# Eight input normalizations of an attention network moved from VectorE to ScalarE, their bias made by GpSimd

## The chip, the cores and the metric

One Trainium2 chip, one of its cores. The metric is the device time of one execution, in microseconds (us). TensorE does the matmuls, VectorE, ScalarE and GpSimd (POOL) the elementwise work, SyncE issues DMAs. Each engine runs its own instructions in order; engines wait for each other through semaphores.

## The reference

Four rounds of cross attention and a feed-forward layer on x of 4 x 512 x 128 floats, each on a normalized input and added to x. The kernel counts them as eight layers: 0, 2 and 6 are attention of 16 heads over 77 context rows, 1 a mixture of 16 experts, 3 a mixture of 8 experts with one expert per row, 4 a local attention, 5 attention and experts, 7 gated experts.

```
def _layernorm(x, axis=-1, eps=1e-05):
    m = jnp.mean(x, axis=axis, keepdims=True)
    v = jnp.var(x, axis=axis, keepdims=True)
    return (x - m) / jnp.sqrt(v + eps)
...
    x = x + _L0_xcond_ref(_layernorm(x, axis=-1), ctx_1024, ctx_1024, condB_tau[:, None], fside_BxS2_0, ...)
    x = x + _L0_ffn_ref(_layernorm(x, axis=-1), L0_ffn_router_w, L0_ffn_router_b, ...)
...
        scores = jnp.einsum('bhqd,bhkd->bhqk', q, k)
        scores = scores * tau[:, :, None, None] + delta[:, None, None, :]
        scores = scores / jnp.sqrt(jnp.asarray(DK, scores.dtype))
        p_attn = jax.nn.softmax(scores, axis=-1)
        x = jnp.einsum('bhqk,bhkd->bhqd', p_attn, v)
```

## The kernel before, in words

The work is cut into units (layer L, batch b); a batch is 512 rows, that is 4 tiles of 128 rows on the 128 partitions. X holds the residual, XN the normalized rows, XT the turned ones. Units run one after the other; each engine's program walks through the same units and steps.

An attention unit has 8 steps p, a pair of heads each. TensorE makes the scores of a pair (lines 568 and 570, four passes, into one of two wide PSUM slots), two pairs ahead; ScalarE takes the exponential (line 1715) and so empties the slot; after every second step TensorE sums the values of four heads (line 590). So score pair p+2 waits for exponential p. Between these steps the engines prepare the next units, at steps that the table PLACES gives as (TensorE, VectorE, ScalarE): the maxima of the next unit's scores (M0 to M3: matmuls at line 549, reductions on VectorE at 1116), turning and placing them (MT: 557, then ScalarE at 1705 and 1706), the projection of queries two units ahead (Q), and the statistics, the normalization and the turn ("stats", "norm", "front"; a + marks those of an attention unit ahead) of an input three units ahead, or of the next layer. SORTED_PLACES does the same for layer 3, whose inputs of batches 0 to 2 are prepared within layer 2. VectorE also finishes the unit before: it joins the heads (1137, 1138), divides (1143 to 1145) at the step that EPILOGUE gives, and adds the output to X (1151).

A normalization goes over three engines. VectorE makes mean and variance (lines 1018 and 1021); POOL adds epsilon (2023) and takes the power -1/2 (2025); VectorE subtracts the mean and multiplies, four instructions of 128x128 (line 1029). Then TensorE turns the rows (505) and ScalarE copies them out (1684). For attention layers POOL adds the output bias to X (2030) once the normalization has read it. Mean, variance and root have two buffers, by the number n of the normalization in the order of the program. In layer 3 POOL's stream also holds the scatter of the rows to their experts (1979), right behind the root of (3,2).

Of the kernel before, what the change touches and what calls it, by code (L numbers as in the profile page):

```python
# [36 lines left out]
PLACES = {  # L37
    0: {"M0": (0, 0, 0), "M1": (1, 0, 0), "M2": (2, 2, 0), "M3": (3, 3, 0), "MT": (5, 3, 7),
        "front": (1, 0, 3), "R": (2, 4, 5), "CT": (7, 6, 7), "Q": (2, 2, 3), "stats+": (0, 6, 0),
        "norm+": (0, 7, 0), "front+": (2, 0, 3), "stats": (1, 0, 0), "norm": (0, 1, 0)},  # L40
    1: {"front": (3, 0, 4), "R": (6, 6, 7), "CT": (11, 9, 11), "M0": (0, 0, 0), "M1": (2, 2, 0),
        "M2": (4, 3, 0), "M3": (8, 6, 2), "MT": (9, 6, 13), "Q": (4, 5, 5), "stats+": (0, 12, 0),
        "norm+": (0, 14, 0), "front+": (0, 0, 2), "stats": (0, 0, 0), "norm": (0, 1, 0)},
    2: {"M0": (0, 0, 0), "M1": (1, 1, 0), "M2": (2, 2, 0), "M3": (5, 5, 2), "MT": (7, 5, 7),
        "front": (1, 0, 2), "R": (2, 3, 3), "CT": (7, 6, 7), "Q": (2, 3, 3), "stats+": (2, 7, 2),
        "norm+": (0, 7, 0), "front+": (0, 0, 1), "stats": (0, 0, 0), "norm": (0, 1, 0)},
    5: {"front": (0, 0, 1), "R": (5, 5, 5), "CT": (7, 6, 7), "M0": (0, 0, 0), "M1": (1, 0, 0),
        "M2": (2, 1, 0), "M3": (4, 3, 1), "MT": (4, 3, 6), "Q": (2, 3, 3), "stats+": (0, 3, 0),
        "norm+": (0, 7, 0), "front+": (0, 0, 2)},
    6: {"M0": (0, 0, 0), "M1": (1, 1, 0), "M2": (2, 2, 0), "M3": (3, 3, 0), "MT": (6, 3, 7),  # L50
        "front": (2, 0, 3), "R": (3, 4, 4), "CT": (7, 6, 7), "Q": (2, 2, 3), "stats+": (0, 6, 0),
        "norm+": (0, 7, 0), "front+": (1, 0, 2), "stats": (0, 0, 0), "norm": (0, 1, 0)},
    7: {"front": (1, 1, 3), "R": (1, 3, 3), "CT": (7, 6, 8), "stats": (0, 0, 0), "norm": (0, 2, 0)},
}


SORTED_PLACES = {
    2: {("stats", 0): (0, 1, 0), ("norm", 0): (0, 3, 0), ("front", 0): (4, 0, 5)},
    3: {("stats", 1): (0, 0, 0), ("norm", 1): (0, 1, 0), ("front", 1): (2, 0, 2), ("R", 0): (3, 3, 4),
        ("rank", 0): (5, 0, 0), ("slots", 0): (0, 5, 0), ("stats", 2): (0, 7, 0), ("norm", 2): (0, 7, 0)},  # L60
}


# [97 lines left out]
def build(nc, A, out):  # L161
    with ExitStack() as ctx:
        def sb(name, shape, dt=F32):
            return ctx.enter_context(nc.sbuf_tensor("s_" + name, shape, dt))

        def sem(name):
            return ctx.enter_context(nc.semaphore(name))
# [262 lines left out]
        for L, b in units:  # L430
# [11 lines left out]
                      if stage == "stats"]  # L442
            if LAYERS[L] == MHA:
                norms.append(("ln2", L, b))
        n_in = {x[1:]: i + 1 for i, x in enumerate(x for x in norms if x[0] == "in")}

        QD = [nc.dram_tensor(f"q_parts{u}", (P, 3, SQ), BF16, kind="Internal").ap() for u in range(2, len(attn_units))]

# [35 lines left out]
        def _(pe):  # L484
# [15 lines left out]
            def turn(job, src, ready, value):  # L500

                pe.wait_ge(ready, value)
                k = start(job, SMALL)
                for i in range(TPB):
                    mm = pe.transpose(PS[:, k, 128 * i:128 * i + 128], src[:, i, :], ident)  # L505
                finish(job, mm)

            def front(L, b):
                turn(("T", L, b), XN[:, TPB * b:TPB * b + TPB, :], s_xn, n_in[L, b])


            def keys(a):
# [476 lines left out]
        def _(dve):  # L989
# [54 lines left out]
            def front_apply(L, b):  # L1044
                norm_apply("in", L, b, tiles(X, b), tiles(XN, b))
# [538 lines left out]
            def stage_of(stage, L, b):  # L1584
                if stage == "stats":
                    front_stats(L, b)
                elif stage == "norm":
                    front_apply(L, b)
                elif stage == "front":
                    pass  # L1590
                elif stage == "rank":
# [81 lines left out]
        def _(act):  # L1673
# [11 lines left out]

            def front(L, b):
                move(("T", L, b), XT[:, b, :], lambda k: PS[:, k, :])

            def make_q(L, b):

# [179 lines left out]
                turn_combine(L, 0)  # L1870

            def stage_of(stage, L, b):
                if stage == "front":
                    move(("T2" if LAYERS[L] == MHA else "T", L, b), XT[:, b, :], lambda k: PS[:, k, :])
                elif stage == "R" and LAYERS[L] == SORTED:
                    sorted_exps(L, b)
                elif stage == "Q":
                    make_q(L, b)
                elif stage == "MT":
                    place_max(L, b)  # L1880
                elif stage == "R":
# [45 lines left out]
        def _(pool):  # L1927
# [63 lines left out]
            for n, (which, L, b) in enumerate(norms):  # L1991
# [245 lines left out]
```

## Time and profile before

| | |
|---|---|
| median of 3 runs | 1062.26 us (1060.49 to 1066.59) |
| the profiled execution's own time | 1073.43 us |
| its span, first to last instruction | 1071.6 us |
| busy: TensorE, VectorE, ScalarE, POOL | 832.8, 638.6, 364.0, 144.6 us |
| granted TensorE clock, mean | 0.880 |
| VectorE's normalizations into XN from X (line 1029) | 128, 35.8 us |

Busy times are sums over the span. An engine's idle time matters only where another one waits for what comes after it. The profile also names what ended a wait; a wait for several things is put down to the one that came last.

### The profile page before, as it was taken

What the parts mean: (1) busy time and instruction counts of PE and PEld (TensorE: products, weight loads), DVE (VectorE), ACT (ScalarE), POOL (GpSimd) and SP (SyncE); (2) the same over time, 40 slices, a digit from 0 to 9 for tenths busy, and PEclk for the clock granted to TensorE, in tenths of its full rate; (3) what the DMA queues carried; (4) which work ended last, traced back from release to release, by engine and by line L of the source; (5) the groups of instructions that cost most, each with busy time, mean ns of one, the idle gap of its engine ahead of it and who ended that gap; (6) DMA issues with size and microseconds to landing.
All of it is one profiled execution on the core that took longest, in us unless ns stands there. A gap on an engine that the chain in (4) does not pass through costs nothing.

```text
span 1071.6 us, 12863 instructions
## 1 busy us (share of the span) xinstructions
PE 832.8 (78%) x4274; PEld 513.7 (48%) x4274; DVE 638.6 (60%) x2093; ACT 364.0 (34%) x496; POOL 144.6 (13%) x193
## 2 busy tenths in 40 slices
PE   2577899999998998883847474466886677789998
PEld 1123367777775652332636352364664323345554
DVE  6656755444643445754414456877776767667764
ACT  2455634343432346540201120012232366432331
POOL 3010000001000003004051316520010100000000
PEclk9589999999999999875968757686998899789999
DMA  6137000000220104101130100010201111000000
GB/s 161 43 111 286 16 1 1 2 1 1 55 63 1 45 1 130 45 1 49 28 93 20 38 1 0 1 66 3 70 19 27 45 45 45 0 1 11 11 11 10
DMA packets 35436, 41.63 MB, mean 39 GB/s; under 512 B 4565, under 2 KB 29342, under 8 KB 34859
## 3 DMA queue, kind: packets, MB, share of 16 engines
q1 hardware_dynamic: 34346, 38.71, 12.4%
q0 software_dynamic: 1024, 2.10, 0.6%
q8 instruction: 36, 0.59, 0.2%
q14 instruction: 30, 0.24, 0.1%
HBM read 24.34 MB, written 9.96 MB: 32 GB/s over the span
## 4 chain that ended last, share of the span: by engine, by line
PE 59%; DVE 26%; issue 6%; ACT 4%; POOL 3%; another core or an unknown queue 1%; DMA 0%; DVEq 0%; ACTq 0%; POOLq 0%
PE psum_all L663 12%; PE psum_all L643 12%; DVE s_nmx L1116 3%; PE psum_all L693 3%; PE psum_all L590 3%; PE psum_all L675 3%; PE psum_all L677 3%; PE psum_all L568 3%; DVE s_att L1143 2%; PE psum_all L570 2%; PE psum_all L549 2%; DVE s_x_normed L1029 2%; PE psum_all L609 2%; DVE s_stats L1018 2%; DVE s_h L1277 2%
## 5 line engine op out<-in xcount | busy, mean ns | idle before, releaser
L1752 ACT ACTIVATE s_hT<-psum_all,s_cols 128x512 f32<-128x512 f32 x160 | 103.0, 684 | 177.8 <-PE psum_all L643 177.8
L1277 DVE SCALAR_TENSOR_TENSOR s_x_resid<-psum_all,s_combine,s_x_resid 128x128 f32<-128x128 f32 x256 | 72.0, 344 | 112.3 <-PE psum_all L663 109.7
L663 PEld LDWEIGHTS psum_all<-s_arena,s_hT 128*128 128x128 f32 x1024 | 123.2, 192 | 31.9 <-issue 30.6
L663 PE MATMUL psum_all<-s_arena,s_hT 128*128 128x128 f32 x1024 | 124.5, 275 | 1.1 <-ACT s_hT L1752 0.6
L643 PE MATMUL psum_all<-s_x_turned,s_arena 128*128 128x512 f32 x256 | 123.4, 605 | 0.0
L1715 ACT ACTIVATE s_hT<-psum_all 77x1024 f32<-77x1024 f32 x96 | 96.0, 1018 | 59.0 <-PE psum_all L570 58.9
L1116 DVE TENSOR_REDUCE s_nmx<-psum_all 128x4 f32<-128x308 f32 x192 | 82.9, 472 | 46.8 <-PE psum_all L549 45.0
L2023 POOL TENSOR_SCALAR s_vare<-s_mv 128x4 f32<-128x4 f32 x40 | 9.2, 229 | 730.8 <-DVE s_mv L1021 730.8
L549 PE MATMUL psum_all<-s_ks,s_t 128*128 128x308 bf16 x192 | 52.2, 325 | 44.8 <-DVE s_nmx L1116 31.7
L568 PE MATMUL psum_all<-s_t,s_ks 128*77 128x512 bf16 x192 | 79.0, 411 | 6.5 <-ACT s_hT L1715 5.5
L570 PE MATMUL psum_all<-s_t,s_ks 128*77 128x512 bf16 x192 | 77.9, 406 | 0.0
L590 PE MATMUL psum_all<-s_hT,s_v 77*32 77x512 f32 x384 | 57.3, 671 | 14.8 <-ACT s_hT L1715 14.7
L505 PE MATMUL psum_all<-s_consts,s_x_normed 128*128 128x128 f32 x128 | 25.3, 332 | 50.3 <-DVE s_x_normed L1029 47.0
L549 PEld LDWEIGHTS psum_all<-s_ks,s_t 128*128 128x128 bf16 x192 | 17.8, 99 | 94.2 <-DVE s_nmx L1116 61.4
L643 PEld LDWEIGHTS psum_all<-s_x_turned,s_arena 128*128 128x128 f32 x256 | 45.0, 195 | 33.2 <-issue 32.7
L1684 ACT COPY s_x_turned<-psum_all 128x512 f32<-128x512 f32 x36 | 21.1, 585 | 94.5 <-PE psum_all L505 84.1
L663 PEld LDWEIGHTS psum_all<-s_w,s_hT 128*128 128x128 f32 x256 | 36.1, 207 | 26.7 <-issue 12.3
L1029 DVE TENSOR_SCALAR s_x_normed<-s_x_resid,s_mv,s_rstd 128x128 f32<-128x128 f32 x128 | 35.8, 342 | 20.5 <-POOL s_rstd L2025 20.5
L1764 ACT ACTIVATE s_hT<-psum_all 128x512 f32<-128x512 f32 x36 | 21.5, 597 | 74.8 <-PE psum_all L677 74.8
L568 PEld LDWEIGHTS psum_all<-s_t,s_ks 128*77 128x77 bf16 x192 | 23.9, 124 | 46.9 <-issue 30.2
L505 PEld LDWEIGHTS psum_all<-s_consts,s_x_normed 128*128 128x128 f32 x128 | 17.5, 168 | 57.5 <-DVE s_x_normed L1029 51.4
L663 PE MATMUL psum_all<-s_w,s_hT 128*128 128x128 f32 x256 | 37.5, 294 | 9.0 <-DVE s_h L1270 5.0
(258 smaller groups left out, 1414.7 us busy)
## 6 DMA issues: line engine op xcount, KB each, us to landing
s_t<-q_parts SPq DMA_DIRECT2D x60, 128.0 KB, 2.8
s_ks<-s_att SPq DMA_DIRECT2D x72, 77.0 KB, 2.1
s_arena<-in_w SPq DMA_DIRECT2D x2, 2048.0 KB, 9.9
q_parts<-s_qparts SPq DMA_DIRECT2D x10, 384.0 KB, 2.3
s_w<-in_w SPq DMA_DIRECT2D x2, 1024.0 KB, 8.8
sorted_x<-s_arena SPq DMA_DIRECT2D x2, 960.0 KB, 7.2
s_arena<-in_w SPq DMA_DIRECT2D x3, 576.0 KB, 4.8
s_t<-sorted_x SPq DMA_DIRECT2D x6, 256.0 KB
```

The lines of the kernel that those rows point to most:

```text
L505: mm = pe.transpose(PS[:, k, 128 * i:128 * i + 128], src[:, i, :], ident)
L549: pe.matmul(o, T1[:, u % QS, g, 128 * i:128 * i + 128], KS1[:, HPG * g:HPG * g + HPG, SK * b:SK * b + SK], start=True, stop=True))
L568: pe.matmul(PS[0:SK, k + y, :], KS1[:, h, keys], T1[:, u % QS, h // HPG, :], start=True, stop=False)
L570: mm = pe.matmul(PS[0:SK, k + y, :], KS2[:, h, keys], T2[:, u % QS, h // HPG, :], start=False, stop=True)
L590: mm = pe.matmul(PS[32 * j:32 * j + 32, k, :], V2[:, b, HPG * g + j, :], Eexp[:, (PAIRS * u + p - 1 + j // 2) % ES, j % 2, :], start=(g % ...
L643: mm = pe.matmul(PS[:, k + c, :], w1[L][:, e, 128 * c:128 * c + 128], XT[:, b, :], start=True, stop=True)
L663: mm = pe.matmul(PS[:, k, 128 * i:128 * i + 128], hT[:, hs, c, 128 * i:128 * i + 128], w2[L][:, e, c, :], start=(c == 0), stop=(c == NC - 1))
L1029: ins = dve.tensor_scalar(dst[:, i, :], src[:, i, :], mv[:, n % 2, i, 0:1], rstd[:, n % 2, i:i + 1], ALU.subtract, ALU.mult)
L1116: read(job, dve.tensor_reduce(nmx[:, u % 2, i, HPG * g:HPG * g + HPG], PS[:, k, 0:HPG * SK].rearrange("p (h s) -> p h s", h=HPG), AX.X, AL ...
L1277: ins = dve.scalar_tensor_tensor(dst[:, t, :], PS[:, k, 128 * i:128 * i + 128], C[:, t, e:e + 1], dst[:, t, :], ALU.mult, ALU.add)
L1715: read(("S", L, b, p), nc.scalar.activation(Eexp[:, (PAIRS * u + p) % ES, :, :], PS[0:SK, k:k + 2, :], ACT.Exp))
L1752: ins = nc.scalar.activation(hT[:, n % HS, c, :], PS[:, k + c, :], ACT.Relu if L == 3 else ACT.Gelu, bias=col(f"b1_{L}", NC * e + c))
```

## The change

Where an attention unit's own plan holds a normalization, ScalarE applies it, as the activation Identity with the root as scale and minus mean times root as bias, one per partition. VectorE then skips it. POOL makes the bias with two more instructions behind the root. The table gives the normalization's step on ScalarE. This holds for the inputs (0,3), (1,0), (2,3), (3,0), (3,1), (3,2), (6,3) and (7,0); those that are prepared before the first unit or within the other layers stay on VectorE.

```diff
@@ PLACES @@
 0:
-        "norm+": (0, 7, 0), "front+": (2, 0, 3), "stats": (1, 0, 0), "norm": (0, 1, 0)},
+        "norm+": (0, 7, 7), "front+": (2, 0, 3), "stats": (1, 0, 0), "norm": (0, 1, 1)},
...
@@ SORTED_PLACES @@
-    2: {("stats", 0): (0, 1, 0), ("norm", 0): (0, 3, 0), ("front", 0): (4, 0, 5)},
+    2: {("stats", 0): (0, 1, 0), ("norm", 0): (0, 3, 3), ("front", 0): (4, 0, 5)},
...
+        on_act = {x[2:] for u in units if LAYERS[u[0]] == ATTN for x in plan(u, "act") if x[1] == "norm"}
+        by_engine = {True: [], False: []}
+        for x in norms:
+            if x[0] == "in":
+                by_engine[x[1:] in on_act].append(x[1:])
+
+        def normed(L, b):
+
+            y = (L, b) in on_act
+            return (s_xna if y else s_xn), by_engine[y].index((L, b)) + 1
...
@@ TensorE, front @@
-                turn(("T", L, b), XN[:, TPB * b:TPB * b + TPB, :], s_xn, n_in[L, b])
+                turn(("T", L, b), XN[:, TPB * b:TPB * b + TPB, :], *normed(L, b))
...
@@ VectorE, norm_stats @@
+                if n >= 2 and norms[n - 2][0] == "in" and norms[n - 2][1:] in on_act:
+                    dve.wait_ge(*normed(*norms[n - 2][1:]))
...
@@ VectorE, stage_of @@
-                    front_apply(L, b)
+                    if (L, b) not in on_act:
+                        front_apply(L, b)
...
@@ ScalarE @@
+            def norm_apply(L, b):
+
+                n = norms.index(("in", L, b))
+                act.wait_ge(s_shift, normed(L, b)[1])
+                for i in range(TPB):
+                    t = TPB * b + i
+                    ins = nc.scalar.activation(XN[:, t, :], X[:, t, :], ACT.Identity, bias=shift[:, n % 2, i:i + 1],
+                                               scale=rstd[:, n % 2, i:i + 1])
+                ins.then_inc(s_xna, 1)
...
@@ POOL @@
+                if which == "in" and (L, b) in on_act:
+                    m = normed(L, b)[1]
+                    pool.tensor_scalar(minus_mean[:, n % 2, :], mv[:, n % 2, :, 0], -1.0, None, ALU.mult).then_inc(s_nm, 1)
+                    pool.wait_ge(s_rstd, n + 1)
+                    pool.wait_ge(s_nm, m)
+                    pool.tensor_tensor(shift[:, n % 2, :], minus_mean[:, n % 2, :], rstd[:, n % 2, :], ALU.mult).then_inc(s_shift, 1)
                 if which == "in" and LAYERS[L] == ATTN:
-                    pool.wait_ge(s_xn, n_in[L, b])
+                    pool.wait_ge(*normed(L, b))
```

The new wait in the statistics keeps a buffer of mean and root from being written while ScalarE still reads it, two normalizations later.

ScalarE in unit (2,3), up to the router's exponential of layer 3, before. The rows of 77x1024 are the exponentials of the steps:

```order
L1705 CAST s_t<-psum_all 32x512
L1706 CAST s_t<-psum_all 32x1536
L1715 ACTIVATE s_hT<-psum_all 77x1024 x3
L1684 COPY s_x_turned<-psum_all 128x512
L1715 ACTIVATE s_hT<-psum_all 77x1024 x2
L1790 ACTIVATE s_combine<-s_combine 128x64
```

The same place with the change:

```order
L1733 CAST s_t<-psum_all 32x512
L1734 CAST s_t<-psum_all 32x1536
L1743 ACTIVATE s_hT<-psum_all 77x1024 x2
L1713 ACTIVATE s_x_normed<-s_x_resid,s_norm_shift,s_rstd 128x128 x4
L1743 ACTIVATE s_hT<-psum_all 77x1024
L1702 COPY s_x_turned<-psum_all 128x512
L1743 ACTIVATE s_hT<-psum_all 77x1024 x2
L1818 ACTIVATE s_combine<-s_combine 128x64
```

The normalization of (3,1) now stands between the second exponential and the third.

VectorE in unit (0,3), from the joining of the heads to the router of (1,0), before:

```order
L1137 SCALAR_TENSOR_TENSOR s_att<-psum_all,s_consts,s_att 128x512
L1138 SCALAR_TENSOR_TENSOR s_att<-psum_all,s_consts,s_att 128x512
L1018 BN_STATS s_stats<-s_x_resid 128x6 x4
L1021 BN_AGGR s_mv<-s_stats 128x2 x4
L1029 TENSOR_SCALAR s_x_normed<-s_x_resid,s_mv,s_rstd 128x128 x4
L1143 RECIPROCAL s_att<-s_att 128x512
L1144 STREAM_SHUFFLE s_att<-s_att 128x512
L1145 TENSOR_TENSOR s_att<-s_att 128x512
L1187 TENSOR_TENSOR s_lg<-psum_all,s_rows 128x64
```

With the change:

```order
L1154 SCALAR_TENSOR_TENSOR s_att<-psum_all,s_consts,s_att 128x512
L1155 SCALAR_TENSOR_TENSOR s_att<-psum_all,s_consts,s_att 128x512
L1035 BN_STATS s_stats<-s_x_resid 128x6 x4
L1038 BN_AGGR s_mv<-s_stats 128x2 x4
L1160 RECIPROCAL s_att<-s_att 128x512
L1161 STREAM_SHUFFLE s_att<-s_att 128x512
L1162 TENSOR_TENSOR s_att<-s_att 128x512
L1204 TENSOR_TENSOR s_lg<-psum_all,s_rows 128x64
```

The division of the heads now follows the statistics directly.

## Rows read from the trace of the kernel before

**Rows 1.** The page's fourth part: the chain that ended last, by engine.

```profile
PE 59%; DVE 26%; issue 6%; ACT 4%; POOL 3%; another core or an unknown queue 1%; DMA 0%; DVEq 0%; ACTq 0%; POOLq 0%
```

**Rows 2.** Groups by line and shape: xcount | busy us, mean ns | idle before, releasers.

```profile
L1764 ACT ACTIVATE s_hT<-psum_all 128x512 f32<-128x512 f32 x36 | 21.5, 597 | 74.8 <-PE psum_all L677 74.8
...
L1698 ACT ACTIVATE s_qf<-psum_all,s_tscale 128x512 f32<-128x512 f32 x12 | 9.3, 777 | 28.9 <-PE psum_all L534 25.3 <-DVE s_tscale L1605 3.6
...
L1736 ACT ACTIVATE s_r<-s_r 128x64 f32<-128x64 f32 x4 | 1.0, 257 | 7.5 <-DVE s_r L1200 7.5
...
L2023 POOL TENSOR_SCALAR s_vare<-s_mv 128x4 f32<-128x4 f32 x40 | 9.2, 229 | 730.8 <-DVE s_mv L1021 730.8
```

**Rows 3.** Timeline at A: start us, us, engine line op, [idle before <-releaser].

```profile
75.19 1.04 POOL L2025 TENSOR_TENSOR s_rstd<-s_vare,s_minus_half 128x4 f32<-128x4 f32 x1
...
76.83 1.42 ACT L1706 CAST s_t<-psum_all 32x1536 bf16<-32x1536 f32 x1
...
78.56 1.93 ACT L1715 ACTIVATE s_hT<-psum_all 77x1024 f32<-77x1024 f32 x2 [0.31 <-PE psum_all L570]
```

**Rows 4.** Timeline at B, unit (0,3), ScalarE and VectorE.

```profile
121.52 1.02 ACT L1715 ACTIVATE s_hT<-psum_all 77x1024 f32<-77x1024 f32 x1 [0.30 <-PE psum_all L570]
...
123.31 1.11 DVE L1029 TENSOR_SCALAR s_x_normed<-s_x_resid,s_mv,s_rstd 128x128 f32<-128x128 f32 x4 [1.55 <-POOL s_rstd L2025]
...
125.17 0.59 ACT L1684 COPY s_x_turned<-psum_all 128x512 f32<-128x512 f32 x1 [0.64 <-PE psum_all L505]
...
128.89 1.02 ACT L1715 ACTIVATE s_hT<-psum_all 77x1024 f32<-77x1024 f32 x1 [1.84 <-PE psum_all L570]
...
130.97 0.26 ACT L1736 ACTIVATE s_r<-s_r 128x64 f32<-128x64 f32 x1 [1.06 <-DVE s_r L1200]
```

**Rows 5.** Timeline at C, around the end of unit (2,0).

```profile
412.45 1.04 POOL L2025 TENSOR_TENSOR s_rstd<-s_vare,s_minus_half 128x4 f32<-128x4 f32 x1
...
413.93 1.93 ACT L1715 ACTIVATE s_hT<-psum_all 77x1024 f32<-77x1024 f32 x2
...
416.46 0.69 PE L549 MATMUL psum_all<-s_ks,s_t 128*128 128x308 bf16 x2 [0.34 <-DVE s_nmx L1116]
...
417.43 0.63 PE L505 MATMUL psum_all<-s_consts,s_x_normed 128*128 128x128 f32 x4 [0.28 <-DVE s_nmx L1116]
```

**Rows 6.** Timeline at D, unit (2,2).

```profile
446.97 1.02 ACT L1715 ACTIVATE s_hT<-psum_all 77x1024 f32<-77x1024 f32 x1 [1.24 <-PE psum_all L570]
...
447.37 1.04 POOL L2025 TENSOR_TENSOR s_rstd<-s_vare,s_minus_half 128x4 f32<-128x4 f32 x1
...
449.83 0.38 PE L568 MATMUL psum_all<-s_t,s_ks 128*77 128x512 bf16 x1
...
454.83 0.69 PE L549 MATMUL psum_all<-s_ks,s_t 128*128 128x308 bf16 x2 [1.31 <-DVE s_nmx L1116]
```

**Rows 7.** Timeline at E, unit (2,3).

```profile
463.01 1.02 ACT L1715 ACTIVATE s_hT<-psum_all 77x1024 f32<-77x1024 f32 x1 [0.30 <-PE psum_all L570]
463.26 1.04 POOL L2025 TENSOR_TENSOR s_rstd<-s_vare,s_minus_half 128x4 f32<-128x4 f32 x1
...
464.79 0.38 PE L568 MATMUL psum_all<-s_t,s_ks 128*77 128x512 bf16 x1
...
467.94 1.07 PE L590 MATMUL psum_all<-s_hT,s_v 77*32 77x512 f32 x8 [1.69 <-ACT s_hT L1715]
```

**Rows 8.** Timeline at F, POOL behind the root of (3,2).

```profile
487.32 1.24 POOL L1979 DMA_INDIRECT sorted_x<-s_x_normed,s_slot_of  x1 [0.20 <-issue]
```

**Rows 9.** Timeline at H, unit (6,3).

```profile
917.12 1.04 POOL L2025 TENSOR_TENSOR s_rstd<-s_vare,s_minus_half 128x4 f32<-128x4 f32 x1
...
917.54 1.96 ACT L1715 ACTIVATE s_hT<-psum_all 77x1024 f32<-77x1024 f32 x2 [0.69 <-PE psum_all L570]
...
920.60 0.38 PE L568 MATMUL psum_all<-s_t,s_ks 128*77 128x512 bf16 x1
```

**Rows 10.** Windows: stretch, us, busy us (x) PE PEld DVE ACT POOL, PEclk, DMA.

```profile
474.00:484.00 10.00, 8.06 (x38) 3.40 (x38) 6.60 (x16) 3.64 (x5) 0.00 (x0) 0.50 0.01 2
```

More of the change, by code:

```diff
@@ L45 @@
         "front": (1, 0, 2), "R": (2, 3, 3), "CT": (7, 6, 7), "Q": (2, 3, 3), "stats+": (2, 7, 2),
-        "norm+": (0, 7, 0), "front+": (0, 0, 1), "stats": (0, 0, 0), "norm": (0, 1, 0)},
+        "norm+": (0, 7, 7), "front+": (0, 0, 1), "stats": (0, 0, 0), "norm": (0, 1, 1)},
     5: {"front": (0, 0, 1), "R": (5, 5, 5), "CT": (7, 6, 7), "M0": (0, 0, 0), "M1": (1, 0, 0),
@@ L51 @@
         "front": (2, 0, 3), "R": (3, 4, 4), "CT": (7, 6, 7), "Q": (2, 2, 3), "stats+": (0, 6, 0),
-        "norm+": (0, 7, 0), "front+": (1, 0, 2), "stats": (0, 0, 0), "norm": (0, 1, 0)},
+        "norm+": (0, 7, 7), "front+": (1, 0, 2), "stats": (0, 0, 0), "norm": (0, 1, 1)},
     7: {"front": (1, 1, 3), "R": (1, 3, 3), "CT": (7, 6, 8), "stats": (0, 0, 0), "norm": (0, 2, 0)},
@@ L57 @@
 SORTED_PLACES = {
-    2: {("stats", 0): (0, 1, 0), ("norm", 0): (0, 3, 0), ("front", 0): (4, 0, 5)},
-    3: {("stats", 1): (0, 0, 0), ("norm", 1): (0, 1, 0), ("front", 1): (2, 0, 2), ("R", 0): (3, 3, 4),
-        ("rank", 0): (5, 0, 0), ("slots", 0): (0, 5, 0), ("stats", 2): (0, 7, 0), ("norm", 2): (0, 7, 0)},
+    2: {("stats", 0): (0, 1, 0), ("norm", 0): (0, 3, 3), ("front", 0): (4, 0, 5)},
+    3: {("stats", 1): (0, 0, 0), ("norm", 1): (0, 1, 1), ("front", 1): (2, 0, 2), ("R", 0): (3, 3, 4),
+        ("rank", 0): (5, 0, 0), ("slots", 0): (0, 5, 0), ("stats", 2): (0, 7, 0), ("norm", 2): (0, 7, 7)},
 }
@@ L206, in build @@
         rstd = sb("rstd", [P, 2, TPB])
+        minus_mean = sb("minus_mean", [P, 2, TPB])
+        shift = sb("norm_shift", [P, 2, TPB])
         mhalf = sb("minus_half", [P, TPB])
@@ L322, in build @@
         s_xn = sem("normed_ready")
+        s_xna = sem("normed_by_scalar_ready")
+        s_shift = sem("norm_shift_ready")
+        s_nm = sem("minus_mean_ready")
         s_bo = sem("bo_added")
@@ L444, in build @@
                 norms.append(("ln2", L, b))
-        n_in = {x[1:]: i + 1 for i, x in enumerate(x for x in norms if x[0] == "in")}
+        on_act = {x[2:] for u in units if LAYERS[u[0]] == ATTN for x in plan(u, "act") if x[1] == "norm"}
[6 more added lines that the diff above has]
+            return (s_xna if y else s_xn), by_engine[y].index((L, b)) + 1
         QD = [nc.dram_tensor(f"q_parts{u}", (P, 3, SQ), BF16, kind="Internal").ap() for u in range(2, len(attn_units))]
@@ L1872, in stage_of @@
             def stage_of(stage, L, b):
-                if stage == "front":
+                if stage == "norm":
+                    if (L, b) in on_act:
+                        norm_apply(L, b)
+                elif stage == "front":
                     move(("T2" if LAYERS[L] == MHA else "T", L, b), XT[:, b, :], lambda k: PS[:, k, :])
```

## Prediction

> **What bounds the kernel now.** I read the chain of waits first. It says whose work the end of the program hangs on: TensorE 59%, VectorE 26%, ScalarE only 4% [rows 1]. So taking work off VectorE looks right at first sight, and ScalarE looks free. But such a share is an average. In the attention units the chain hops: scores on TensorE, an exponential on ScalarE, values on TensorE, with VectorE's maxima of the next unit between. So I read second the price of the pieces by line and shape [rows 2], and third the timeline around each place where a normalization moves. What the reader should look for there is the last column: how long ScalarE had paused before the exponential that will now stand behind a normalization, and who waits for that exponential.
>
> **What moves.** A unit is (layer, batch); p0 to p7 are its eight exponentials, S0 to S7 their scores, T the turn of a normalized input. Eight normalizations of four instructions each leave VectorE: (0,3) in unit (0,0), (1,0) in (0,3), (2,3) in (2,0), (3,0) in (2,2), (3,1) and (3,2) in (2,3), (6,3) in (6,0) and (7,0) in (6,3). I call them A, B, C, D, E, F, G, H. TensorE's and SyncE's streams stay as they are, so no matmul and no DMA is moved. ScalarE gets 32 instructions, POOL 16. No table load is added.
>
> **The price on ScalarE.** No row shows a 128x128 ACTIVATE from SBUF with a scale and a bias per partition. An exponential of 64 columns takes 257 ns [rows 2]. Each further column costs 0.82 ns (1.02 us for 1024 columns [rows 7] against 597 ns for 512 [rows 2]), so 128 columns take about 310 ns. Scale and bias as operands add 777 - 597 = 180 ns [rows 2]: 490 ns. Two exponentials in a row take 1.93 us, 0.11 less than two alone [rows 3], so four normalizations hold ScalarE for 4 x 0.39 = 1.57 us. Bounds: VectorE's own 1.11 us for the four [rows 4] below, 4 x 0.49 = 1.96 us above. I take 1.57, from the rows of the engine itself.
>
> The Trainium skill (VectorE: DVE Perf Modes, on the TRN2 errata) gives ScalarE's SBUF operations 224 cycles and one for each column at 1.2 GHz, whatever their operands: an estimate of 0.29 us each, and about 0.7 us held by four. By it the sum below would be some 5.9 us smaller. Another of its pages (ScalarE: Activation LUTs, What ACT_TABLE_LOAD costs) adds some 93 ns for each per-partition operand, and with that the trace agrees (90 ns each [rows 2]).
>
> **The price on POOL.** Behind the reciprocal root come a 128x4 multiplication by -1 (229 ns, as its sibling [rows 2]) and a 128x4 product. The product lies between 0.23 and 1.04 us (the power on the same shape [rows 3]); I take 0.23, since the power is another kind of operation. With the hand-over between them I put the bias 0.5 us behind the root (upper bound 1.35). POOL has nothing else to do there, except at F.
>
> **Place by place**, each against the times of the profiled execution.
>
> A. ScalarE is busy until 78.25 placing the maxima; the root ended at 76.23, so the bias is no wait. ScalarE then paused 0.31 us before p0 and p1 at 78.56 [rows 3]. Now it comes to p0 at 78.16 + 1.57 = 79.73: 1.17 late, and S2, which needs the bank that p0 empties, is late with it. VectorE gains nothing: the joining of heads that comes next needs the unit's last values from TensorE. **+1.2.** G repeats this pattern: **+1.2.**
>
> B. VectorE waits 1.55 us for the root and spends 1.11 on the normalization [rows 4]; its reciprocal can start 2.66 earlier. But on ScalarE p2 stood at 121.52; now the bias comes at 123.7, the four end 125.32, and p2, p3 and the copy of T follow at 125.32, 126.23 and 127.15. That copy stood at 125.17, so the router's matmul and p5 behind it are 1.98 late: p5 goes from 128.89 to 130.87. The router's exponential paused 1.06 us for VectorE and stood at 130.97; now VectorE is early and ScalarE is late, and it starts when p5 lets go, 131.78 [rows 4]. What follows hangs on ScalarE. **+0.8**: VectorE's gain only pays part back.
>
> C. The root ended at 413.49, so the normalization runs from 414.0 to 415.57. ScalarE went from the maxima straight into p0 at 413.93: p0 is 1.64 late, and S2 with it. VectorE's joining of the heads is up to 2.66 earlier, so TensorE's two waits for VectorE between S2 and T, 0.34 and 0.28 us, go away [rows 5]: 1.64 - 0.62. **+1.0** (between 0 and 1.6).
>
> D. The bias comes at 448.9, so p4 goes from 446.97 to 450.5, 3.5 late. S6 stood at 449.83 and needs p4: 451.65, 1.8 late. VectorE's division is 1.1 earlier and TensorE's wait of 1.31 us for it at 454.83 shrinks [rows 6]. So between 1.8 - 1.3 = 0.5 and 1.8; I take **+1.1**, near the middle.
>
> E. The dearest. The root ends at 464.30, the bias at 464.8, the four end at 466.4. But p2, which stood at 463.01, is queued behind them: 3.4 late. S4 stood at 464.79 and now waits for p2 to end, 467.57; T, its copy and p3 are queued behind S4, so the values at 467.94 come at 470.75 [rows 7]. Nothing on VectorE pays back: it went idle after this normalization. **+2.8.**
>
> F. ScalarE is idle and T is far from needed. But POOL starts the scatter 0.2 us after the root, on the chain [rows 8]; two more instructions stand before it. **+0.5.**
>
> H. p1 and p2 ran together from 917.54; the bias is ready at 918.65, so p2 starts at 920.22 and ends 921.24. S4 stood at 920.60, now 921.38 [rows 9]. VectorE's earlier division ends into a wait for the router. **+0.8.**
>
> Sum: 1.2 + 0.8 + 1.0 + 1.1 + 2.8 + 0.5 + 1.2 + 0.8 = 9.4 us later, nothing of it hidden, since each place pushes a serial chain.
>
> **The clock.** At E TensorE now stands still for 2.8 us in front of a wait of 1.7 us. Eight value matmuls after that 1.7 us still took 1.07 us [rows 7], while from 474 to 484 the granted clock is 0.50, the lower level of 1.2 GHz, with 8.06 us of work in 10 [rows 10]. I expect the fall to come about 5 us sooner; 4 us of work at half rate instead of 2 is **+2**. C and D make TensorE wait 1.6 and 1.8 us longer; each may cost the same (0 to 2), which I leave to the range.
>
> So 11.4 us on the profiled execution's own 1073.4 (its span of 1071.6 and 1.8 around it), which makes 1084.8. That execution is 11 us above the median of the runs, 1062.3; put on the median, 1073.7. Ends of the unknown prices: 1.11 us at the seven places but F, and no change of clock, is +6.2; 1.96 us, and the bias 0.8 us later at B to F and H, is +17.
>
> **Rivals.** Faster or slower here means by over 0.5% (5.3 us), about what a measurement of this kernel tells from no change.
>
> *VectorE's release wins.* B and C give 2.66 each and D 1.11: 6.4 us, 1055.9. For it: ScalarE is a small share of the chain. It decides the other way from where the exponential behind the normalization has a pause of at least 1.57 us plus the bias's lateness before it. The pauses are 0.31 at A, 0.30 at B and E, 1.24 at D, none at C [rows 3, 4, 5, 6, 7]. Chance 0.08.
>
> *Cheap ScalarE.* If the operands cost nothing on this shape, the four hold it 4 x (0.31 - 0.10) = 0.84 us: 9.4 - 7 x 0.73 = 4.3, 1066.6. Pauses further on that swallow half of the pushes give about the same. Against it: the 180 ns that operands cost on the larger shape [rows 2]. Chance 0.22. The errata rule of the Trainium skill (VectorE: DVE Perf Modes) would come to about this here.
>
> *More clock, late bias.* C and D fall to the lower level too (+4), or the product costs like the power (0.8 at six places, +4.9): about 1078. For it: at E the rows already show a fall soon after one such wait [rows 7, 10]. Chance 0.25.
>
> **The numbers.** Forecast 1073.7, chance 0.45, its own range 1069 to 1077. Slower 0.45 + 0.25 = 0.70, same 0.22, faster 0.08. The range leaves out the release and some of each end: 1064 to 1081.
>
> **What would show it.** In the changed profile: ScalarE's groups of four, near 490 ns each; p2 of unit (2,3) starting some 3.4 us later after p1's start than it does now, with TensorE's scores waiting for it; VectorE without the 1.55 us waits for the root, and busy 8 x 1.11 = 8.9 us less; POOL's scatter 0.7 us behind the root. It would be wrong if the four took under 0.9 us, or if TensorE showed no longer wait for the exponentials behind them.

## The result and the profile after

The changed kernel takes 1080.43 us (median of 4 runs, 1073.91 to 1081.67), the kernel before beside it 1064.42 us (4 runs). The ratio on record is **1.0126, 95% interval 1.0096 to 1.0156**: 13.4 us slower. (The two medians of four runs differ by 16.0 us.) The profiled execution has a span of 1079.8 us, only 8.2 over that of before. Much of the difference between these two numbers lies with before: its profiled execution was 11 us above the median of its first runs, at a granted clock of 0.880, where 31 runs of the same kernel in a later series had a median clock of 0.889. So times are compared by ratios here, and the two traces by place.

The groups of the changed kernel by line and shape (xcount, busy us and mean ns, idle time before them and who ended it):

```profile
L1713 ACT ACTIVATE s_x_normed<-s_x_resid,s_norm_shift,s_rstd 128x128 f32<-128x128 f32 x32 | 13.2, 482 | 17.9 <-POOL s_norm_shift L2062 17.8
...
L2059 POOL TENSOR_SCALAR s_minus_mean<-s_mv 128x4 f32<-128x4 f32 x8 | 1.9, 241 | 0.7
L2062 POOL TENSOR_TENSOR s_norm_shift<-s_minus_mean,s_rstd 128x4 f32<-128x4 f32 x8 | 1.6, 200 | 1.2
L1046 DVE TENSOR_SCALAR s_x_normed<-s_x_resid,s_mv,s_rstd 128x128 f32<-128x128 f32 x96 | 26.6, 341 | 9.6 <-POOL s_rstd L2056 9.6
```

The first row is the price on ScalarE: 482 ns each, where the prediction worked out 490 from [rows 2, 3]. Its last column is the second half of the price: 17.9 us in which ScalarE stood at the head of its queue, waiting for POOL's bias. The second and third rows are what POOL now does behind each root. The fourth is what VectorE keeps: 96 instructions of the 128 (35.8 us and 20.5 us of waits for the root before, 26.6 and 9.6 now). VectorE did get its release. The new wait in its statistics cost nothing: the instructions that stand behind it had 0.3 us of idle time before them in both traces. The Trainium skill gives ScalarE's SBUF operations 224 cycles and one for each column at 1.2 GHz (VectorE: DVE Perf Modes, TRN2 errata), an estimate of 0.29 us. With the 93 ns that the Trainium skill gives for each of the two per-partition operands (ScalarE: Activation LUTs, What ACT_TABLE_LOAD costs) the estimate is 0.48 us, and the measured 0.482 agrees with the two together and not with the first alone.

Place E, unit (2,3), in the timeline of the changed kernel (start, us, engine, line, operation, [idle before it and who ended that]); [rows 7] are the rows of before that answer to these:

```profile
467.78 1.04 POOL L2056 TENSOR_TENSOR s_rstd<-s_vare,s_minus_half 128x4 f32<-128x4 f32 x1
...
468.90 0.24 POOL L2059 TENSOR_SCALAR s_minus_mean<-s_mv 128x4 f32<-128x4 f32 x1
469.29 0.20 POOL L2062 TENSOR_TENSOR s_norm_shift<-s_minus_mean,s_rstd 128x4 f32<-128x4 f32 x1
469.52 1.65 ACT L1713 ACTIVATE s_x_normed<-s_x_resid,s_norm_shift,s_rstd 128x128 f32<-128x128 f32 x4 [2.50 <-POOL s_norm_shift L2062]
471.08 1.00 ACT L1743 ACTIVATE s_hT<-psum_all 77x1024 f32<-77x1024 f32 x1
472.13 0.65 PE L583 MATMUL psum_all<-s_t,s_ks 128*77 128x512 bf16 x1 [2.87 <-ACT s_hT L1743]
473.85 1.06 PE L520 MATMUL psum_all<-s_consts,s_x_normed 128*128 128x128 f32 x4
...
480.18 3.42 PE L763 MATMUL psum_all<-s_router,s_x_turned 128*128 128x8 f32 x16
```

Read it downwards. The root ends at 468.82, the bias 0.67 us later; ScalarE has waited 2.50 us and then is held until 471.08, and only then comes p2, whose scores had been there for over 3 us. TensorE stood for 2.87 us in front of S4 until p2 ended. The last row shows what goes with it: the router's sixteen matmuls take 3.42 us, while before they took 1.85:

```profile
469.83 1.85 PE L748 MATMUL psum_all<-s_router,s_x_turned 128*128 128x8 f32 x16
```

The windows show why (stretch, us, busy us and instructions of PE, PEld, DVE, ACT and POOL, granted clock, DMA share, GB/s). Before:

```profile
467.00:474.00 7.00, 4.63 (x32) 2.82 (x32) 2.11 (x8) 2.31 (x4) 0.00 (x0) 0.99 0.00 0
474.00:508.00 34.00, 15.28 (x64) 9.12 (x65) 17.35 (x43) 4.81 (x7) 10.76 (x12) 0.50 0.13 39
508.00:515.00 7.00, 5.34 (x35) 3.94 (x34) 5.74 (x22) 3.14 (x5) 0.22 (x1) 1.00 0.09 28
```

and after:

```profile
464.00:471.40 7.40, 4.75 (x25) 1.62 (x22) 3.26 (x11) 4.87 (x8) 1.70 (x4) 0.99 0.00 1
471.40:519.00 47.60, 24.52 (x98) 14.03 (x99) 17.28 (x39) 10.27 (x16) 10.15 (x12) 0.50 0.09 28
519.00:526.00 7.00, 5.96 (x38) 4.43 (x37) 5.12 (x27) 2.53 (x3) 1.28 (x2) 1.00 0.10 28
```

The fall to the lower level of 1.2 GHz is there in both kernels. After the change it comes while TensorE stands in front of S4, and the stretch is 47.6 us long, not 34.

The other places, by the lag of one instruction (its start in the changed trace minus its start in that of before), and the same from a run in which only some of the eight are moved:

| place | predicted | lag in the changed kernel | grows by | by itself, in another run |
|---|---|---|---|---|
| A, p7 to next p0 | 1.2 | -0.71 to +0.56 | 1.27 | 1.27 |
| B, p1 to p7 | 0.8 | 0.55 to 5.20 | 4.65 | 1.56 |
| C, p7 to p2 of the next unit | 1.0 | 3.52 to 4.80 | 1.28 | 1.29 |
| D, p3 to p7, then next p0 | 1.1 | 4.55 to 6.48, then 4.31 | 1.93, then -0.24 | 1.93, then -0.24 |
| E, p1 to S4, then p5 | 2.8, with clock 4.8 | 4.31 to 7.34, then 12.12 | 3.03, then 7.81 | 2.86, then 5.95 |
| F, the first scatter | 0.5 | 12.14 to 13.23 | 1.09 | 1.11 |
| G, p7 to next p0 | 1.2 | 5.58 to 6.85 | 1.27 | 1.27 |
| H, p1 to p6 | 0.8 | 8.31 to 9.61 | 1.30 | 0.91 |

The growths sum to 18.4 us, but the lag ends at 8.2, since more differs between two executions than the eight places. Between 556 and 564 us, where the change moves nothing, the lag falls by 3.5 us in the changed trace and by 3.5 to 3.8 in each of the twelve others, that of the unchanged kernel among them: there the profiled execution of before was itself late (TensorE stood 3.23 us for ScalarE, and 1.24 in the changed trace). From there to 660 us the changed kernel had 10 us less at the lower level, and its lag falls by another 3.2.

At 664 us of before, in layer 4, the lag then rises by 3.0 us. Four VectorE instructions of 128x64 take longer there, one of them 6.95 us, while POOL works beside them; the first row is before, the second the changed kernel:

```profile
663.81 4.45 DVE L1528 TENSOR_TENSOR s_att<-s_att 128x64 f32<-128x64 f32 x4
668.44 7.36 DVE L1545 TENSOR_TENSOR s_att<-s_att 128x64 f32<-128x64 f32 x4
```

The sixteen instructions of this line take 15.4 to 15.8 us in eight of the ten traces of kernels built on the changed one, E alone and E with slack (below) among them, 12.6 in the other two, and 12.5 in all four of the kernel before and the turn moved alone. None of the eight normalizations is near, and what brings it on stays open. In seven of the eight traces the lag falls by 1.7 us again between 780 and 800 us. So up to 3 us of the time of most versions may be this, and not the price of a place.

### The profile page after: what moved, and what is told of

Read it like the earlier page. It is cut to its first block and busy times, and to the rows that moved or that the text cites. A ratio compares the mean times of both kernels' runs of the same rounds, so it can differ in the third digit from the quotient of the medians.

```text
span 1079.8 us, 12884 instructions
## 1 busy us (share of the span) xinstructions
PE 834.0 (77%) x4274; PEld 511.1 (47%) x4274; DVE 632.7 (59%) x2061; ACT 376.2 (35%) x528; POOL 148.1 (14%) x209
## 5 line engine op out<-in xcount | busy, mean ns | idle before, releaser
L583 PE MATMUL psum_all<-s_t,s_ks 128*77 128x512 bf16 x192 | 81.6, 425 | 16.5 <-ACT s_hT L1743 15.6
L585 PE MATMUL psum_all<-s_t,s_ks 128*77 128x512 bf16 x192 | 80.6, 420 | 0.0
L1294 DVE SCALAR_TENSOR_TENSOR s_h<-psum_all,s_combine,s_h 128x128 f32<-128x128 f32 x128 | 35.9, 343 | 13.4 <-PE psum_all L678 12.2
```

What stands on the lines that cost most here:

```text
L583: pe.matmul(PS[0:SK, k + y, :], KS1[:, h, keys], T1[:, u % QS, h // HPG, :], start=True, stop=False)
L585: mm = pe.matmul(PS[0:SK, k + y, :], KS2[:, h, keys], T2[:, u % QS, h // HPG, :], start=False, stop=True)
L1294: ins = dve.scalar_tensor_tensor(dst[:, t, :], PS[:, k, 128 * i:128 * i + 128], C[:, t, e:e + 1], dst[:, t, :], ALU.mult, ALU.add)
```

## The experiments

All are ratios to the kernel before, in runs beside it on the same chip, with the 95% interval. Behind the first row there are three series, each on a chip of its own: E alone to on POOL, before as a variant to turn only, and the last four.

| run | on ScalarE | ratio | interval |
|---|---|---|---|
| changed kernel | all eight | 1.0126 | 1.0096 to 1.0156 |
| E alone | E | 1.0083 | 1.0056 to 1.0109 |
| all but E | the other seven | 1.0076 | 1.0044 to 1.0109 |
| later | all; B, D, E, H behind the next exponential | 1.0125 | 1.0089 to 1.0162 |
| on POOL | none, all eight on POOL | 1.0130 | 1.0098 to 1.0162 |
| before, as a variant | none | 0.9981 | 0.9960 to 1.0003 |
| step 7 | A, C, F, G | 1.0015 | 0.9992 to 1.0039 |
| E with slack | E, behind p2, turn one step later | 0.9975 | 0.9960 to 0.9991 |
| turn only | none, turn of E one step later | 0.9951 | 0.9931 to 0.9970 |
| B, D, H | B, D, H | 1.0031 | 1.0009 to 1.0053 |
| E later | E, behind p2 | 1.0048 | 1.0023 to 1.0074 |
| changed, slack at E | all eight | 1.0080 | 1.0049 to 1.0111 |
| turn only, again | none, turn of E one step later | 1.0000 | 0.9977 to 1.0023 |

**Which places.** Two runs split E from the rest; the diff of the first (the second has the other seven in the braces):

```diff
-        on_act = {x[2:] for u in units if LAYERS[u[0]] == ATTN for x in plan(u, "act") if x[1] == "norm"}
+        on_act = {x[2:] for u in units if LAYERS[u[0]] == ATTN for x in plan(u, "act") if x[1] == "norm"} & {(3, 1)}
```

> Only the normalization of (3,1), in unit (2,3) (place E), is on ScalarE; the other seven stand on VectorE as before. Theory (the exponential p2 is queued behind the four ACTIVATEs, which wait for POOL's bias): p2 of unit (2,3) some 3.7 us later against p1 than in the kernel before, the scores S4 some 3.0 us later, and TensorE's lower clock begins sooner behind them: 3 us of chain and 0 to 5 us of clock, a ratio to the kernel before of 1.003 to 1.008. Rival (the loss is spread evenly over the eight places, and what the trace shows at E is an accident of the clock): an eighth of 13 us, 1.5 us, a ratio of 1.001 to 1.002.

> The changed kernel with (3,1) alone put back on VectorE. Theory: the other seven pushes stay (A, C and G some 1.25 us each, B and H about 1, F 1), 5 to 8 us over the kernel before, a ratio of 1.005 to 1.008 against 1.0126 for all eight; p2 of unit (2,3) stands where it stood before, 1.3 us behind p1. Rival (even spread): seven eighths of the loss, a ratio of 1.011.

E alone costs 1.0083, just above the upper end of what its theory gave and far from an even share; the rest 1.0076, as its theory had it. In the trace of E alone the order is that of the changed kernel:

```profile
464.79 1.65 ACT L1713 ACTIVATE s_x_normed<-s_x_resid,s_norm_shift,s_rstd 128x128 f32<-128x128 f32 x4 [2.33 <-POOL s_norm_shift L2062]
466.34 1.00 ACT L1743 ACTIVATE s_hT<-psum_all 77x1024 f32<-77x1024 f32 x1
467.40 0.65 PE L583 MATMUL psum_all<-s_t,s_ks 128*77 128x512 bf16 x1 [2.69 <-ACT s_hT L1743]
...
473.95 3.42 PE L763 MATMUL psum_all<-s_router,s_x_turned 128*128 128x8 f32 x16
```

and the lower level again comes with the wait: 0.74 from 467 to 474 us, 0.50 from there to 511. The seven others were split once more.

> Only the four normalizations of step 7 are on ScalarE, (0,3), (2,3), (3,2) and (6,3), places A, C, F and G; B, D, E and H stand on VectorE as before. Theory: ScalarE comes to the next unit's first exponential 1.25 us late at A, C and G, and the scatter at F is 1 us late: 4 to 5 us in all, a ratio of 1.003 to 1.005. Rival (at these places the delay is taken up before the unit ends, and the loss of the seven places beside E is the clock's at B, D and H): a ratio of 1.000 to 1.002.

> Only (1,0), (3,0) and (7,0) are on ScalarE, places B, D and H. By difference of the runs so far (all but E 1.0076, step 7 alone 1.0015) these three hold 0.6%. Theory (at B and H exponential p2 and the turn stand behind the normalization, at D exponential p4): a ratio of 1.003 to 1.007, the larger part of it at B, with a lower clock of TensorE behind B. Rival (the parts don't add up, and the three are taken up inside their units): under 1.002.

Step 7 gave 1.0015, with no change inside the interval, which is what the rival expected. The trace shows A, C and G 1.27 to 1.29 us late as predicted, and the lag gained still stands at p7 of the unit behind each of them, so the pushes are real and aren't taken up inside the unit as the rival had it; whether 4 us of them reach the end isn't settled by this number, since the unchanged kernel in the same series gave 0.9981. B, D and H together cost 1.0031, at the low end, the larger part at B as expected (1.56 us by the lag). The three groups sum to 0.0015 + 0.0031 + 0.0083 = 0.0129, close to the 0.0126 of the whole, but E alone and the seven, from one series, sum to 0.0159, and the seven at once (0.0076) came dearer than their two groups (0.0046). The intervals allow all of this, so the ratios don't settle how the parts add up. The chance of such a series was measured by the kernel before run as a variant:

> The kernel before, unchanged, run as if it were a variant: how far a ratio and a profile differ by chance. Both theories: a ratio of 1.000, within 0.002. The profiled execution of before was 8 us over the median of its later runs with a mean granted clock of 0.880 against 0.891; if that was the clock's chance, this profile has a clock nearer 0.89, a time nearer 1065, and TensorE's lower clock still begins at about 474 us in unit (2,3). If it begins at 467 to 469 here too, the earlier fall in the changed kernel is not the change's doing.

0.9981: at least two tenths of a per cent come by chance. The lower level began at 473 us, as before, and was as long (34 us). The profiled execution was again above its median (1067.5 us of span at 0.881), so the hoped-for undisturbed profile it was not.

**What at E costs: the queue, or more.** The first try moved four of the normalizations one step down in ScalarE's program.

```diff
-        "norm+": (0, 7, 7), "front+": (2, 0, 3), "stats": (1, 0, 0), "norm": (0, 1, 1)},
+        "norm+": (0, 7, 7), "front+": (2, 0, 3), "stats": (1, 0, 0), "norm": (0, 1, 2)},
...
-        "norm+": (0, 7, 7), "front+": (1, 0, 2), "stats": (0, 0, 0), "norm": (0, 1, 1)},
+        "norm+": (0, 7, 7), "front+": (1, 0, 2), "stats": (0, 0, 0), "norm": (0, 1, 2)},
...
-    2: {("stats", 0): (0, 1, 0), ("norm", 0): (0, 3, 3), ("front", 0): (4, 0, 5)},
-    3: {("stats", 1): (0, 0, 0), ("norm", 1): (0, 1, 1), ("front", 1): (2, 0, 2), ("R", 0): (3, 3, 4),
+    2: {("stats", 0): (0, 1, 0), ("norm", 0): (0, 3, 4), ("front", 0): (4, 0, 5)},
+    3: {("stats", 1): (0, 0, 0), ("norm", 1): (0, 1, 2), ("front", 1): (2, 0, 2), ("R", 0): (3, 3, 4),
```

> All eight on ScalarE, but at B, E and H the four ACTIVATEs stand one step later (behind p2, not ahead of it) and at D behind p4. What they read, their number and their price stay. Theory (order in ScalarE's queue): p2 of units (0,3), (2,3) and (6,3) and p4 of (2,2) stand where they stood before; at E the scores S4 go with p2, so their push of 3.0 us goes to under 1, at D the push goes, at B and H the turn is 1 to 1.7 us late instead; the time falls by 3 to 8 us against the changed kernel, a ratio to the kernel before of 1.005 to 1.009. Rival (ScalarE's hold of 1.65 us and the extra hand-over cost the same wherever they stand): the ratio stays at 1.0126, within 0.002.

A miss: 1.0125, though p2 of (0,3) and of (2,3) did stand on time again, and p4 of (2,2) too (p2 of (6,3) was 0.5 us late). Where p2 goes first, it is the turn that TensorE reaches before its input is there. So the reason held by the prediction, p2 in ScalarE's queue, is not the whole of it. The same with E alone (the last line of the diff, and the braces of the first run):

> Only (3,1) on ScalarE, behind p2, with its turn left where it stood: half of the way to the run with slack. Theory now (not p2 alone, TensorE's standing still counts, and the turn is late by the bias and the ACTIVATEs too): p2 and S4 on time, the turn 1.0 to 1.7 us late, the lower clock begins at 467 to 470 us all the same, and the ratio is 1.003 to 1.007, between the 0.9975 of the run with slack and the 1.0083 with p2 late as well. The theory of the prediction (p2 in ScalarE's queue is the whole cause): 1.000 to 1.002.

1.0048, between the two. Its trace has p2 and S4 on time, and this:

```profile
464.37 1.65 ACT L1713 ACTIVATE s_x_normed<-s_x_resid,s_norm_shift,s_rstd 128x128 f32<-128x128 f32 x4 [1.19 <-POOL s_norm_shift L2062]
...
466.07 0.65 PE L520 MATMUL psum_all<-s_consts,s_x_normed 128*128 128x128 f32 x4 [1.10 <-ACT s_x_normed L1713]
468.40 1.08 PE L605 MATMUL psum_all<-s_hT,s_v 77*32 77x512 f32 x8 [1.69 <-ACT s_hT L1743]
471.14 3.42 PE L763 MATMUL psum_all<-s_router,s_x_turned 128*128 128x8 f32 x16
```

TensorE stands 1.10 us in front of the turn, then 1.69 in front of the values as it always did, and the router's matmuls again run at half rate; the lower level lasts 41 us:

```profile
463.00:469.80 6.80, 4.01 (x25) 1.66 (x22) 0.00 (x0) 4.23 (x8) 1.10 (x3) 0.96 0.00 0
469.80:510.60 40.80, 21.29 (x88) 13.34 (x87) 19.46 (x50) 5.41 (x8) 10.25 (x12) 0.50 0.10 33
```

The next run, again with E alone on ScalarE, takes the turn out of TensorE's way as well; its companion has the new place of the turn in the kernel before, with the normalization left on VectorE.

```diff
-    3: {("stats", 1): (0, 0, 0), ("norm", 1): (0, 1, 1), ("front", 1): (2, 0, 2), ("R", 0): (3, 3, 4),
+    3: {("stats", 1): (0, 0, 0), ("norm", 1): (0, 1, 2), ("front", 1): (3, 0, 3), ("R", 0): (3, 3, 4),
```

> Only (3,1) is on ScalarE, behind the exponential p2 and not ahead of it, and its turn T on TensorE (and the copy of T on ScalarE) stands one step later, behind the values and the scores S5. So neither p2 nor TensorE's next matmuls wait for the normalization. Theory (what cost 8.8 us at this place is that TensorE's stream stood still behind the late exponential and the late turn, not the work on ScalarE and POOL): S4 and the values stand where they stood in the kernel before, the router's matmuls come 0.5 to 1.5 us later, the lower clock begins no sooner than 474 us, and the ratio is 1.000 to 1.003. Rival (the longer way root, bias, ACTIVATEs, turn, router is itself the chain, wherever the turn stands): 1.005 or more.

> The kernel before with the turn T of (3,1) and its copy one step later, as in the run with slack, and the normalization on VectorE as before: what moving the turn costs or gives by itself. Theory: the router's matmuls come 0.5 to 1 us later, the values 0.6 us earlier; a ratio of 0.999 to 1.002. The run with slack stands within 0.2% of this one if ScalarE's part is free there; if it is 0.4% or more above this one, the longer way over POOL and ScalarE costs by itself.

With slack the time is no longer above that of before, 0.9975, with the same POOL and ScalarE instructions as E alone:

```profile
461.34 1.65 ACT L1713 ACTIVATE s_x_normed<-s_x_resid,s_norm_shift,s_rstd 128x128 f32<-128x128 f32 x4 [1.20 <-POOL s_norm_shift L2062]
462.89 1.00 ACT L1743 ACTIVATE s_hT<-psum_all 77x1024 f32<-77x1024 f32 x1
464.04 1.07 PE L605 MATMUL psum_all<-s_hT,s_v 77*32 77x512 f32 x8 [2.11 <-ACT s_hT L1743]
...
465.93 0.60 PE L520 MATMUL psum_all<-s_consts,s_x_normed 128*128 128x128 f32 x4
...
467.25 1.92 PE L763 MATMUL psum_all<-s_router,s_x_turned 128*128 128x8 f32 x16 [0.72 <-issue]
```

The turn waits for nothing, the router runs at full rate, and the lower level begins at 471 us, which is where 474 of before lies in this trace (it is 2.5 to 3.9 us ahead there), and lasts 34 us. So most of what E cost was TensorE's waits behind the normalization and what follows them, not the work on ScalarE and POOL. A part is left: p3 now stands behind the four ACTIVATEs, and the values wait 2.11 us for it, where they wait 0.34 with the turn alone:

```profile
462.72 1.06 PE L590 MATMUL psum_all<-s_hT,s_v 77*32 77x512 f32 x8 [0.34 <-ACT s_hT L1715]
```

The lag from p1 to p5 of this unit puts the four runs in order: it grows by 5.95 us in E alone, by 3.74 in E later and by 1.38 with slack, and falls by 0.39 with the turn alone. The ratio of the run with slack is 0.24% above that of the turn alone, between the 0.2% and the 0.4% of the expectation, so the times leave open whether ScalarE's part is free; the two traces put it at 1.8 us. Moving the turn with VectorE's normalization gave 0.9951 (with the router's matmuls 0.5 us earlier against p1, not later as expected), and a repeat in another series 1.0000:

> The kernel before with the turn of (3,1) and its copy one step later, as in the run with the turn alone, again and on whatever chip this is. If its 0.9951 was a gain of the edit: 0.993 to 0.998, with the lower clock in unit (2,3) beginning no sooner than before. If it was chance (the unchanged kernel against itself gave 0.9981): 0.998 to 1.002.

That gain was chance, or too small for these series. It is one kernel twice, and the two intervals don't meet (0.9931 to 0.9970, 0.9977 to 1.0023): from series to series a ratio moves by up to half a per cent, more than its interval says. So small ratios of different series are no proof by themselves, and no version tried is faster than the kernel before beyond doubt.

**All eight with slack at E.** The changed kernel with the diff of the run with slack:

> The changed kernel, all eight on ScalarE, with the slack of the earlier run at E (behind p2, the turn one step later). Theory: E's part goes (1.0083 minus 0.9975 is 1.1%) and the other seven stay: a ratio of 1.002 to 1.006, against 1.0126 for the changed kernel. Rival (the parts replace one another, the clock falls behind whatever wait comes first): 1.009 or more.

1.0080 [1.0049, 1.0111], where the changed kernel had 1.0126. In the trace E's part goes (from p1 to p5 the lag grows by 1.57 us, not 7.81), and the ratio is about the 1.0076 of the seven others. It lies between the theory's 1.006 and the rival's 1.009, and its interval meets that of the changed kernel, so the time alone decides for neither. The expectation took off too much: it subtracted the run with slack, which lies below 1, perhaps by chance.

**VectorE's release without ScalarE.** In this run POOL makes the normalization itself, behind the root:

```diff
+                if which == "in" and (L, b) in on_pool:
+                    pool.wait_ge(s_rstd, n + 1)
+                    for i in range(TPB):
+                        t = TPB * b + i
+                        ins = pool.tensor_scalar(XN[:, t, :], X[:, t, :], mv[:, n % 2, i, 0:1], rstd[:, n % 2, i:i + 1],
+                                                 ALU.subtract, ALU.mult)
+                    ins.then_inc(s_xnp, 1)
```

> The eight normalizations are made by GpSimd (POOL), four 128x128 instructions right behind the root; no bias is made, and ScalarE has nothing of them. It takes the block of ScalarE away and keeps VectorE's release. Theory (the release of VectorE is worth little on the chain; the loss was ScalarE's queue): within 0.5% of the kernel before, with no exponential late by more than 0.5 us, and the turns as late as POOL is slower than VectorE. Rival (VectorE's release is worth the 6.4 us of its shorter waits, hidden in the changed kernel by ScalarE's delay): a ratio of 0.993 to 0.996. Other rival (POOL is far slower on this shape, some 1 us for each 128x128): the turns are 3 us late and the ratio is over 1.005.

1.0130, by the third way of those expected: POOL is slow, 780 ns for each instruction, and the turn at E is 2.1 us late.

```profile
465.08 3.12 POOL L2063 TENSOR_SCALAR s_x_normed<-s_x_resid,s_mv,s_rstd 128x128 f32<-128x128 f32 x4
468.26 0.81 PE L522 MATMUL psum_all<-s_consts,s_x_normed 128*128 128x128 f32 x4 [1.98 <-POOL s_x_normed L2063]
474.34 3.42 PE L765 MATMUL psum_all<-s_router,s_x_turned 128*128 128x8 f32 x16
```

As a measure of the whole release the run fails for that reason. At A, C and G it still tells something, since there no turn waits for POOL: the lag doesn't change at A (-0.68 to -0.67) and G (2.91 to 2.91), and falls by 0.51 at C. At these three VectorE's release is worth 0, 0 and 0.5 us.

## Why the prediction was right, and where a term was off

**Right in sign, size and kind.** It gave 11.4 us; measured are 13.4 by the ratio. Put on the prediction's 1062.3 that is 1075.7, inside its own range of 1069 to 1077; the median of 1080.43 lies above that and near the upper end of the whole range, closer to the 1078 of the rival with more clock. The forecast of 1073.7 lies under the median of 1080.43 for three reasons: 2 us are missing in the sum, before's median is 1064.4 with its fourth run and not 1062.3, and the four runs of the changed kernel are spread over 8 us, with their median above what the ratio gives (1.0126 x 1064.4 = 1077.8).

**That the total came so near is in part luck.** By place the lags sum to 18.4 us and not to 11.4: B and E cost 6.9 more than forecast and D 1.3 less, and about 5 us of the sum don't show in the ratio. Two slips in the sums are small: the row that the prediction cites gives an overlap of 0.11 us, so 0.38 and not 0.39 for each normalization, and the upper end of +17 leaves out the +2 of the clock.

**The price on ScalarE** was right: 482 ns for 490, and the next exponential starts 1.56 us behind the first of the four at E (469.52 to 471.08) for 1.57. This takes away the rival of the cheap ScalarE. VectorE's normalizations took 9.2 us less for the 8.9 forecast, VectorE as a whole only 5.9, as the sixteen instructions in layer 4 took 3.0 more. **The bias** came 0.67 us behind the root at E, not 0.5: two hand-overs lie in it. The product took 0.20 us, so the late bias of the third rival is not what made up the rest.

**A, C and G** came within 0.3 us of their terms (1.27, 1.28 and 1.27). The chain there is as the prediction has it, e.g. at A:

```profile
76.12 1.42 ACT L1734 CAST s_t<-psum_all 32x1536 bf16<-32x1536 f32 x1
...
77.57 1.65 ACT L1713 ACTIVATE s_x_normed<-s_x_resid,s_norm_shift,s_rstd 128x128 f32<-128x128 f32 x4
...
79.12 1.91 ACT L1743 ACTIVATE s_hT<-psum_all 77x1024 f32<-77x1024 f32 x2
...
80.26 0.38 PE L583 MATMUL psum_all<-s_t,s_ks 128*77 128x512 bf16 x1 [1.33 <-ACT s_hT L1743]
```

The scores S2 now wait 1.33 us for p0 [rows 3]. **H** came at 1.30 and 0.91 for 0.8, of which 0.98 and -0.29 are left one exponential later, at p7. **D** was +1.1: p4 is 3.7 us late as worked out (3.5), p7 1.93, but the next unit starts 0.24 us sooner. VectorE's division stands 1.1 us earlier against the rest and TensorE's 1.31 us wait of [rows 6] is gone; a short fall of the clock that before had behind it at 457 us is gone too. The traces of E with slack and of the turn alone (both runs) leave D as it was and lack that fall as well, and there the next unit starts 1.45 us sooner. Against them D costs 1.2 us, near its term; whether the edit at D is what takes the fall away stays open.

**F** was 1.09 for 0.5: the two instructions take 0.44 us, but the scatter starts 0.62 us behind the product, not 0.2 behind the root as in [rows 8], so that it comes 1.29 behind the root where the prediction looked for 0.7. That the scatter costs the end as much isn't shown.

```profile
498.22 1.04 POOL L2056 TENSOR_TENSOR s_rstd<-s_vare,s_minus_half 128x4 f32<-128x4 f32 x1
499.34 0.24 POOL L2059 TENSOR_SCALAR s_minus_mean<-s_mv 128x4 f32<-128x4 f32 x1
499.73 0.20 POOL L2062 TENSOR_TENSOR s_norm_shift<-s_minus_mean,s_rstd 128x4 f32<-128x4 f32 x1
500.55 1.24 POOL L2010 DMA_INDIRECT sorted_x<-s_x_normed,s_slot_of  x1 [0.63 <-issue]
```

**The term that was off is the clock.** At E the scores were 3.03 us late for 2.8. The fall of the clock did come sooner, as the prediction said, but "4 us of work at half rate instead of 2 is +2" is too small: it began at 471.4, that is 467 on the time of before, 7 us sooner and not 5, and from S4 to p5 the lag grows by another 12.12 - 7.34 = 4.8 us. The same happened at B, where the prediction had no clock term: TensorE stands 2.13 us in front of the turn, and behind it come 10 us at 0.50 (3.3 us in the run with B, D and H alone):

```profile
126.15 0.79 PE L520 MATMUL psum_all<-s_consts,s_x_normed 128*128 128x128 f32 x4 [2.13 <-ACT s_x_normed L1713]
```

```profile
120.00:126.60 6.60, 4.13 (x24) 1.45 (x21) 6.49 (x14) 3.93 (x7) 1.70 (x4) 0.99 0.00 0
126.60:136.60 10.00, 9.88 (x34) 4.25 (x36) 4.30 (x28) 5.13 (x9) 0.00 (x0) 0.50 0.01 2
136.60:140.00 3.40, 2.20 (x17) 0.57 (x12) 0.00 (x0) 1.92 (x2) 0.00 (x0) 0.97 0.00 0
```

In the two other runs that have B as it is here, the lag from p1 to p7 grows by -0.36 (all but E) and 0.21 us (changed, slack at E): there a short fall came ahead of the turn, the turn waited 0.77 and 1.30 us, and no fall followed. So B's part hangs on where the clock falls. The rival "more clock" put such a fall at C and D; it came at B, and harder at E.

**One reason was too narrow.** The prediction laid E on p2 in ScalarE's queue. Freeing p2 alone brought E from 1.0083 to 1.0048 only (by the lag from 5.95 to 3.74 us); the turn, late by the bias and the ACTIVATEs, is a second wait of TensorE's, and both had to go (0.9975). **VectorE's release**, the rival with 0.08, is nothing or half a microsecond at A, C and G, where it could be measured alone; at B and D it was not.

## What to carry to other kernels

Before work is moved to an engine because its share of the chain is small, look at what stands next in that engine's program: an in-order engine that waits at the head of its queue for an operand holds up everything behind it, and here a 1.6 us job behind a 2.5 us wait made TensorE stand for 2.9. Move such work only to a place where its operand is ready and both its successor in the queue and its consumer have slack, and price a new wait of TensorE with the lower clock that can follow it, which here cost more than the wait.

## What the runs showed of the hardware that was not expected

- A wait of 1.1 to 2.9 us more in front of TensorE went with another clock behind it: the router's sixteen matmuls in unit (2,3) took 1.85 to 1.95 us in the nine profiles without such a wait, and 3.42 in all five with it (the changed kernel, E alone, later, E later and on POOL). The stretch at the lower level behind E lasted 34 us in eight of the nine (27 in two pieces in the ninth) and 41 to 48 us in the five (41 in two pieces with E alone). It began 3.6 to 7 us sooner on the time of before in the five, but 2.7 us sooner in the ninth too, where no wait was added.
- Four VectorE instructions of 128x64 in layer 4 took 4.45 us in the trace of before and 7.36 in that of the changed kernel, one of them 6.95, while POOL's 128x512 instructions ran beside them in both. The runs don't show what decides between the two.
- POOL takes 3.12 us for four 128x128 instructions with two per-partition operands, where VectorE takes 1.11 [rows 4] and ScalarE 1.65. As its power on 128x4 takes 1.04 [rows 3], the small shapes of the kernel before told nothing of this.
